# Causal masks of the odd pairs of heads: from VectorE's minima to GpSimd's selections, in a software-pipelined two-layer transformer kernel

### What is the reference?

```
def _L0_attn_ref(x, Wq, bq, Wk, bk, Wv, bv, Wp, bp):
    ...
    def _make_mask(T):
        m = jnp.tril(jnp.ones((T, T), dtype=jnp.float32))
        cols = jnp.arange(T)
        keep_col = cols % STEP_DIM != STEP_DIM - 1
        return m * keep_col[None, :].astype(jnp.float32)
    ...
    att = jnp.einsum('bhtd,bhsd->bhts', q, k) * (1.0 / math.sqrt(D))
    mask = _make_mask(T)
    att = jnp.where(mask[None, None, :, :] == 0, -jnp.inf, att)
    att = jax.nn.softmax(att, axis=-1)
    y = jnp.einsum('bhts,bhsd->bhtd', att, v)
    y = y.transpose(0, 2, 1, 3).reshape(B, T, C)
    return y @ Wp + bp
```

### Which lines change?

Four of the eight minima leave VectorE: the stages `f_b1`, `f_b3`, `f_b5` and `f_b7` are struck from its list, and the order of what stays is kept. GpSimd gets four stages `f_x1`, `f_x3`, `f_x5`, `f_x7`. Their lag is 2, one more than that of `f_b`, and they stand at the head of GpSimd's turn; as its list ends with `f_r` for the next item, they follow in time the exponentials that they wait for. Each waits for its pair's exponential and then zeroes the hidden part by five selections in place, by a comparison of column and partition instead of a tile: for each of the two heads the kept keys of both blocks in 2x96 and 2x30 columns, and 2x2 columns for both heads together. The last raises a new semaphore, `f_masked`; `f_v0` and `f_v1` wait for it beside `f_probs`. Two entries of `WARM` change: 4 fillers instead of 2 ahead of `f_v1` in turn 1, and 1 instead of 3 ahead of `g_sq` in turn 2.

```
-    "gpsimd": [("g_p", 3), ("g_r", 3), ("f_r", 1)],
+    "gpsimd": [("f_x1", 2), ("f_x3", 2), ("g_p", 3), ("f_x5", 2), ("f_x7", 2), ("g_r", 3), ("f_r", 1)],
...
-    (1, "f_v1"): 2, (1, "f_n0"): 3, (1, "f_q"): 1, (1, "f_t2"): 15, (1, "f_a0"): 7, (2, "ff_b"): 3,
-    (2, "g_t"): 6, (2, "g_sq"): 3, (2, "f_t"): 2, (2, "g_a0"): 5, (2, "g_b3"): 2, (2, "g_b4"): 3, (2, "f_a0"): 1,
+    (1, "f_v1"): 4, (1, "f_n0"): 3, (1, "f_q"): 1, (1, "f_t2"): 15, (1, "f_a0"): 7, (2, "ff_b"): 3,
+    (2, "g_t"): 6, (2, "g_sq"): 1, (2, "f_t"): 2, (2, "g_a0"): 5, (2, "g_b3"): 2, (2, "g_b4"): 3, (2, "f_a0"): 1,
...
-                self.pr = signal(h + "_probs", NH // 2)
+                self.pr = signal(h + "_probs", NH // 4 if h == "f" else NH // 2)
...
+        f_masked = signal("f_masked", NH // 4)
...
+                if stage.startswith("f_x"):
+
+                    n2 = int(stage[3:])
+                    slot = 2 * n2 % NPF
+                    po.wait_ge(f_exp.sem, f_exp.at(b, n2 + 1))
+                    settled(po)
+                    for h in range(2):
+                        for base, step_, at, n in ((0, 1, 0, KEPT), (2, 3, KEPT, TS1 - KEPT)):
+                            t = fpr[:, slot + h, at:at + 2 * TS1].rearrange("p (n t) -> p n t", n=2)[:, :, 0:n]
+                            po.affine_select(out=t, in_=t, compare_op=ALU.is_ge, fill=0.0, base=base,
+                                             pattern=[[0, 2], [step_, n]], channel_multiplier=-1)
+                    t = fpr[:, slot:slot + 2, 2 * TS1:TS]
+                    po.affine_select(out=t, in_=t, compare_op=ALU.is_ge, fill=0.0, base=2 + 3 * (TS1 - KEPT),
+                                     pattern=[[0, 2], [3, P - TS1]], channel_multiplier=-1).then_inc(f_masked.sem, 1)
...
-                    pe.wait_ge(sig.pr.sem, sig.pr.at(b, 4 * n4 + 4))
+                    if layer is f:
+                        pe.wait_ge(sf.pr.sem, sf.pr.at(b, 2 * n4 + 2))
+                        pe.wait_ge(f_masked.sem, f_masked.at(b, 2 * n4 + 2))
+                    else:
+                        pe.wait_ge(sg.pr.sem, sg.pr.at(b, 4 * n4 + 4))
```

More of the change, by code:

```diff
@@ L98 @@
     "vector": [("f_a2", 1), ("g_d0", 3), ("f_a3", 1), ("f_a4", 1), ("f_a5", 1), ("g_d1", 3), ("g_d2", 3),
-               ("g_d3", 3), ("ff_b", 2), ("g_s", 2), ("f_b0", 1), ("f_w", 1), ("g_y", 2), ("f_b1", 1),
[6 rows of a table removed]
+               ("g_d3", 3), ("ff_b", 2), ("g_s", 2), ("f_b0", 1), ("f_w", 1), ("g_y", 2), ("g_d4", 3),
[3 rows of a table added]
+               ("g_a4", 2), ("f_q", 0), ("g_z", 3), ("g_a5", 2), ("f_k", 0), ("f_o", 1), ("g_a6", 2), ("f_z", 1),
+               ("moe0", 3), ("g_a7", 2), ("moe1", 3), ("g_m", 2), ("route", 3), ("f_a0", 0), ("f_a1", 0),
+               ("count", 3)],
 }
```

### Where does the old version spend its time?

The page is one execution under the profiler, slowest core; times in us unless marked ns, Lnnn a source line. Parts: engine busy times, 40 slices in busy tenths (PEclk is TensorE's granted clock), DMA queues, the critical chain, the costliest instruction groups (busy, mean ns, idle before and its releaser), DMA issues.

```text
span 1032.5 us, 24481 instructions
## 1 busy us (share of the span) xinstructions
PE 975.6 (94%) x8391; PEld 758.4 (73%) x8391; DVE 839.4 (81%) x1844; ACT 719.6 (70%) x1249; POOL 85.5 (8%) x94
## 2 busy tenths in 40 slices
PE   7899999999999999999999999999999999989886
PEld 4557687878787787878787887878787877766543
DVE  5455879989898989989898989889898989886653
ACT  1134486877969696877869596868779696858571
POOL 4000100000101000000101010000001010000000
PEclk9899999999999999999999999999999999999999
DMA  3730402212112112112121112022121121010100
GB/s 89 192 52 9 64 6 44 41 32 50 32 36 45 32 30 44 28 32 51 32 46 36 31 41 42 20 37 45 32 50 32 31 50 32 12 33 11 33 11 10
DMA packets 45867, 40.68 MB, mean 39 GB/s; under 512 B 6642, under 2 KB 45580, under 8 KB 45836
## 3 DMA queue, kind: packets, MB, share of 16 engines
q1 hardware_dynamic: 45836, 40.28, 19.9%
HBM read 10.28 MB, written 4.11 MB: 14 GB/s over the span
## 4 chain that ended last, share of the span: by engine, by line
PE 46%; DVE 18%; issue 14%; ACT 14%; DMA 4%; SPq 3%; DVEq 0%; ACTq 0%
PE bank L1036 11%; PE bank L813 4%; PE pair L959 4%; PE bank L822 4%; PE bank L850 4%; ACT gpr L747 3%; DMA g_K<-nl_ 3%; DVE g_ext L1223 3%; PE bank L1013 2%; ACT gpr L753 2%; PE pair L947 2%; ACT fpr L730 2%; PE pair L998 2%; ACT gpr L750 2%; DVE gpr L1245 2%
## 5 line engine op out<-in xcount | busy, mean ns | idle before, releaser
L1245 DVE SCALAR_TENSOR_TENSOR gpr<-gpr,bank 128x1004 f32<-128x1004 f32 x128 | 150.4, 1195 | 49.5 <-PE bank L987 47.5
L747 ACT ACTIVATE gpr<-pair 128x1004 f32<-128x1004 f32 x128 | 128.5, 1004 | 73.8 <-PE pair L998 73.6
L1223 DVE TENSOR_REDUCE g_ext<-pair 128x4 f32<-128x1004 f32 x128 | 151.4, 1194 | 9.8 <-PE pair L959 9.7
L753 ACT ACTIVATE gpr<-gpr 128x1004 f32<-128x1004 f32 x128 | 128.6, 1031 | 3.0 <-DVE gpr L1245 3.0
L750 ACT ACTIVATE gpr<-gpr 128x1004 f32<-128x1004 f32 x128 | 130.5, 1031 | 0.1
L1036 PE MATMUL bank<-f_yt,w 128*128 128x251 f32 x512 | 121.4, 382 | 0.2 <-ACT f_yt L663 0.2
L730 ACT ACTIVATE fpr<-pair 96x760 f32<-96x760 f32 x128 | 98.7, 787 | 12.8 <-PE pair L981 12.8
L1036 PEld LDWEIGHTS bank<-f_yt,w 128*128 128x128 f32 x512 | 92.4, 190 | 9.2 <-ACT f_yt L663 0.7
L1235 DVE TENSOR_TENSOR fpr<-fpr,causal 96x508 f32<-96x508 f32 x128 | 88.3, 700 | 6.0 <-ACT fpr L730 6.0
L776 ACT ACTIVATE h<-bank,col 128x251 fp8e4<-128x251 f32 x128 | 53.4, 469 | 42.4 <-PE bank L1036 40.5
L998 PE MATMUL pair<-g_Q,g_K 128*128 128x251 f16 x512 | 76.3, 272 | 5.2 <-ACT gpr L747 3.9
(11 more groups left out here) (221 smaller groups left out, 2109.7 us busy)
## 6 DMA issues: line engine op xcount, KB each, us to landing
f_Q<-f_qh SPq DMA_DIRECT2D x32, 128.0 KB, 3.4
f_K<-f_kh SPq DMA_DIRECT2D x32, 128.0 KB, 3.8
g_Q<-g_qh SPq DMA_DIRECT2D x32, 128.0 KB, 3.4
g_K<-g_kh SPq DMA_DIRECT2D x32, 128.0 KB, 3.8
xs<-in_x SPq DMA_DIRECT2D x16, 128.0 KB
f_Q<-f_ql SPq DMA_DIRECT2D x16, 128.0 KB, 4.3
f_K<-f_kl SPq DMA_DIRECT2D x16, 128.0 KB, 4.4
g_Q<-g_ql SPq DMA_DIRECT2D x16, 128.0 KB, 4.3
```

The source lines that it names most:

```text
L747: ac.activation(slots, sco.bank(stage)[:, :, 0:2 * T], ACT.Ln).then_inc(g_log.sem, 1)
L753: ac.activation(slots, slots, ACT.Exp, scale=-1.0).then_inc(sg.pr.sem, 1)
L1223: ve.tensor_reduce(g.ext[:, :, 2 * n2:2 * n2 + 2].rearrange("p k j -> p j k"), sco.bank(stage)[:, :, 0:2 * T].rearrange("p h (k t) -> p h ...
L1245: ve.scalar_tensor_tensor(t, t, CLOSEST, shift[:, None, 0:2 * T].to_broadcast([P, 2, 2 * T]), ALU.max, ALU.subtract).then_inc(g_shift.sem, 1)
```

### How fast was the old version?

| | |
|---|---|
| time, median of 3 runs | 1032.77 us (1031.97 to 1033.67) |
| the profiled execution's own time | 1034.79 us |
| its span, first to last instruction | 1032.5 us |
| granted TensorE clock, mean over the span | 0.993 |
| busy over the span: PE, DVE, ACT, POOL | 975.6, 839.4, 719.6, 85.5 us |
| VectorE's minima (L1235) | 128 instructions, 88.3 us |

### What happened to the run time?

Run time stayed within half a per cent, down by 0.19%.

The changed kernel takes 1031.97 us (median of 20 runs, 1028.94 to 1035.3), the kernel before 1033.11 us beside it (20 runs, 1030.85 to 1036.85). The ratio is 0.9981, with a 95% interval of 0.9972 to 0.999: some 2.0 us less, between 1.0 and 2.9. The forecast was -1.1 us and 1031.7 us.

A forecast was written before the change was run, and what follows sets the result against it. TensorE was taken to bound the kernel, busy 56.08 of 57.48 us a turn. Loop -0.8 and ends -0.3 made -1.1 us: 1031.7 us from the 1032.77 median, called "the same" (within 0.2%); range 1028.6 to 1036.5.

The forecast's parts named there:

- the one wait: In the loop, the first load of `g_q` waits for `g_d4` behind `f_b1`'s minimum; removing it gives -0.16 us per turn.
- The loss x at `g_y`: Selections of `f_x1` hold the three small VectorE steps of `g_y`; taken as 0.10 us a turn, bounds 0 to 1.05.
- half of its 0.29 us left: At `g_y`, a selection that is met has on average half left, less 0.13 us, for each of three steps.
- its own sum: Whole kernel, with loss x at `g_y` in all 15 turns that have it: -2.6 + 15x us.
- nothing is lost at `g_y`: Faster rival: x = 0, as two-element steps may fit between two selections; -2.6 us, 1030.2 us, chance 0.30.
- the prediction's own sign: Forecast is wrong if the loop's turn moves by over 0.15 us from 57.48, or TensorE waits for `f_masked` there.
- its loop term: Over the loop's turns: 13 x (-0.16 + 0.10) = -0.8 us.
- The price of the selections: On GpSimd, 0.35 us for 2x96, 0.23 for 2x30, 0.18 for 2x2; 1.35 us a pair at most.
- the row of 565 ns: Earlier selection with pattern in rows of three, 96 elements; as the other bound, it would make a pair 3.0 us.
- Turn 1: `f_v1` starts later, at about 61.2, as `f_x7` follows `f_b6`'s minimum on a serial chain: +0.5 us.
- Turn 2: `g_kl`, held by `f_b3`'s minimum, gains 0.43 us, and with it `g_p` and `g_sq`; -0.33 with the 0.10 of `g_y`.
- Turn 16: Fillers ahead of `g_q` wait 0.91 us for `g_d4`, which comes 0.59 earlier: -0.45 us after the 0.10 and `g_yt`.

The follow-up runs named there:

- `f_b1` alone: Against the kernel before, only the pair `f_b1` is masked by GpSimd, with the fillers of before: loop turn 57.32 us, ratio 0.9984 (0.9967 to 1.0001).
- the other three: Against the kernel before, only `f_b3`, `f_b5`, `f_b7` are masked by GpSimd, with the changed kernel's fillers: loop turn 57.46 us, ratio 1.0009.
- the kernel that has no selections: The kernel before with `f_b1` placed behind `g_d4` in VectorE's order, GpSimd doing nothing new: loop turn 57.33 us, ratio 0.9972.
- the long instructions: Kernel before plus one unused long GpSimd instruction over `g_y` each turn: 128x768 addition, turn 58.07 us, ratio 1.0084; or 128x1536 selection, 58.08 us, 1.0078.
- the six more selections: The changed kernel with six further GpSimd selections of 192 elements ahead of those of `f_x1`: loop turn 57.63 us, ratio to before 1.0024.
- the one shifted run: The changed kernel with 16 unused one-column memsets more at the start of VectorE's program: loop turn 57.33 us, one run of 1032.44 us.
- one and the same kernel (`f_b1` and `f_b4` moved): Kernel before with `f_b1` behind `g_d4` and `f_b4` behind `nl_` in VectorE's order: loop turn 57.23 us, ratio 0.9975; repeated unchanged, 57.25 us, 0.9983.
- the kernel with seven pairs: Against the changed kernel, GpSimd masks all pairs but `f_b2`, with the same fillers: loop turn 57.23 us, ratio to before 0.997.

### Why was the prediction right, and where it was not?

**What bounds the kernel, and the one wait.** Right. TensorE's wait for `g_d4` was the only place in the loop where the four minima counted: `f_b1` alone gives all of the 0.16 us, the other three 0.01, and the wait is gone.

**The loss x at `g_y`: the step that failed.** It was taken as 0.10 us a turn and measured as nothing: the loop turn agrees to 0.01 us with that of the kernel that has no selections. The mechanism is real, as the long instructions (0.60 us) and the six more selections (0.31 us) show, and the 0.13 us by which a held instruction's wait ends ahead of the recorded end, read from one minimum in the earlier trace rows, came out as 0.14. What failed is the average over a chance meeting, "half of its 0.29 us left". (Nor does 0.10 follow from these words: half of 0.29 less 0.13 is 0.015 us a step, 0.05 for three.) The loop has one meeting per step, the same to 0.01 us in all 15 turns, and with 0.13, 0.14 and 0.09 us left all three fall just short of the point from which it costs. That they do hangs on how neighbouring selections overlap: each starts 0.04 us ahead of the recorded end of the one before it. End to end, the same five durations would leave the first step 0.21 us and, with what follows, cost about 0.12 us a turn, worked out by the rule above. No row of before showed that overlap; the prediction had it as "a little" and did not use it here. With x = 0 its own sum gives -2.6 us; its rival "nothing is lost at `g_y`" is what happened in the loop, though the reason given for it, that two elements fit in between, fell. By the prediction's own sign, a turn that moves by over 0.15 us from 57.48, its loop term was wrong, if by little: 57.32.

**The price of the selections.** Right: 0.35, 0.23 and 0.19 us. In the loop `f_x7` ends 1.3 us ahead of `f_v1`, where 1.0 was forecast, and TensorE doesn't wait for it. No selection ran at the 5.9 ns an element of the row of 565 ns in the earlier trace rows.

**Turn 1.** Forecast +0.5, measured +0.49, and the run with the other three pairs has it too. **Turn 2.** Forecast 0.43 earlier at `g_kl`, or 0.33 with the loss at `g_y`; measured 0.40.

**Turn 16.** Forecast -0.45; the interval itself gained 0.51 and the next one lost 0.37, so -0.14 stays. The loss goes with the place of VectorE's code, as far as the one shifted run shows, and no row of before could tell it.

**The sum.** From the first `g_p` to the last the trace has -1.9 us (855.43 to 853.52): -1.8 up to turn 15, then -0.51 and +0.37. The +0.49 of turn 1 and the -0.40 of turn 2 lie ahead of that and are read at one step each. How much of them reaches the whole isn't shown: the stretch from `f_v1` of turn 1 to `g_kh` of turn 2 took 40.91 us before and 41.38 in the changed kernel, but it also took 40.89 and 41.22 us in two profiles of one and the same kernel (`f_b1` and `f_b4` moved). If both count in full, the terms make -1.8 us, against -2.0 us by the ratio and -1.1 us by the two medians. The forecast had -1.1 us. That its time of 1031.7 us lies so near the measured median of 1031.97 is in good part luck: x was too dear by 1.5 us over 15 turns, turn 16 too favourable by 0.3 us offsets only a fifth of it, and the scatter of the medians did the rest. By the ratio the gain was some 0.9 us larger than forecast, at the edge of what the forecast called the same. Its range, too, begins at 1028.6 and not where its words put it, two us below x = 0, which would be 1028.2.

### What carries over to other kernels?

Before work is moved to another engine, look for what waits behind it: here one minimum out of four stood ahead of a step that TensorE waited for, and putting that step first in the same list gave all of the loop's gain without the other engine. Where instructions of two engines exclude each other, a loop repeats one meeting exactly, so the loss is there in each turn or in none: keep both ends in the range, and read from the new trace what is left of the one at the start of the other. A cheap gain of some tenths of a us can be lost again at a place that the change doesn't touch, so measure by intervals inside the trace and not by the whole time alone.

### What did the runs show of the hardware?

- A VectorE instruction of two elements with its inputs in SBUF is held by a GpSimd selection as a large one is. It lost what was left of the other less 0.14 us: 0.60 of 0.73 and 0.74, 0.11 of 0.25 and 0.26, 0.06 of 0.20 (in turn 16 of the kernel with seven pairs), nothing of 0.14 or less.
- A selection costs about 0.19 us and 0.7 to 0.9 ns an element: 0.19 us for 4, 0.23 for 60, 0.35 for 192 and 1.59 for 1536 elements a partition; back to back, one of 192 elements starts 0.31 us after the other.
- The holding goes the other way too: a GpSimd multiplication that starts during a minimum takes 1.45 us instead of 1.16.
- With sixteen instructions more at the start of VectorE's program a loss of 0.36 us at the program's end was gone, in one profile.
- A transfer of 8 KB during which an instruction packet of 16 KB ran landed in 3.5 to 3.7 us instead of 1.8, in each of the three profiles that have such a meeting.
